# Edge windows issued ahead of x, low part of x built by TensorE, ACT's checks split up, and means shared between ACT and VectorE

## The chip, the cores and the metric

The kernel runs on one core of a Trainium2 chip. The time is the device time of one execution in microseconds; 711.22 us is the median of three runs of the kernel before.

## The reference

A graph layer with 3125 nodes, 128 features and 53125 edges, sorted by destination. Two stages follow each other, each added to x and followed by a layer norm. The first is a pair of convolutions that average over the incoming edges; the second adds messages that are turned by one of three matrices according to the edge's type.

```python
def mean_agg(h): return segment_sum(h[src], dst, num_segments=3125) * deg_inv[:, None]
def sage(h, W_self, W_neigh, b): return h @ W_self + mean_agg(h) @ W_neigh + b

h = relu(sage(x, W_self1, W_neigh1, b1))              # 128 -> 150
x = layernorm(x + sage(h, W_self2, W_neigh2, b2))     # 150 -> 128

scale = (edge_weight + 1) * 0.5                       # for edges of type 1
msgs = sum over r in 0..2 of mask(type == r) * (x[src] @ W[r].T) * (scale if r == 1 else 1)
out = segment_sum(msgs, dst) + x
out = relu((out - running_mean) * rsqrt(running_var + 1e-5) * gamma + beta)
x = layernorm(x + out)
```

## The kernel before

The nodes lie in 25 tiles of 125. Every engine has its own hand-written program; the order on an engine is the order of its code, and semaphores tie the engines together. `Fori` is a loop on the engine, so its body can hold two tiles (index `u`, the buffer).

**The head (0 to 68 us).** A sample of the destinations tells where each tile's edges start (`start_i`). Then each of 25 windows of edges is loaded into `win`, nine by SP, nine by ACT, seven by GpSimd (`window_loads`, L477 to L488); each queue counts on its own semaphore, and `windows_landed` waits for all three. SP issues the load of x ahead of its windows (L505), in one transfer to 125 partitions, and the nine weight loads behind them. From the windows VectorE computes an edge's source tile, whether it is a self edge that is not the last of its destination, and a bucket (L985 to L996); for that it needs `next_step`, the next edge's destination less this one's, which GpSimd subtracts (L648). It then makes one-hot marks (`marks_by_tile`, L1000); TensorE (PE) adds them up to prefixes (L1509), ACT copies these out (L737), VectorE multiplies (L1020), and PE sums the products to ranks (L1524).

Beside this, ACT makes the f16 high part of x (L713, `xhl[:, :, 0:F]`), and GpSimd subtracts it from x (L650, `x_low`); ACT scales the rest by 2048 into the low half of `xhl` after the branch (L775). GpSimd also makes the row numbers 3*src + type (L652, L654). ACT checks that inputs keep within limits: `sum_outside` (L720 to L728) sums, for either sign, what sticks out of a limit, into one column of `outside` each. The two checks of x and the four of `w1s` and `w1n` stand ahead of the prefix copies, those of the other weights, the biases and the edge weights behind them. PE sums the columns (L1529) between the two halves of the rank sums. From all that VectorE makes one flag (L1045 to L1048), on which every engine branches: to the fast program described here, or to a general one.

**The sort (70 to 125 us).** For every tile VectorE makes a one-hot record (`make_record`, L1060 and L1067), up to four ahead of PE, which sorts it with 18 products (`sort_tile`, L1549); ACT copies the result out (`keep_sorted`).

**The first aggregation (125 to 254 us).** For tile t VectorE makes one-hots in two halves (`tile_hot`, L1095), which have one buffer each; PE builds from them the 25 blocks of the adjacency (`build`, L1576); ACT copies these to `adj` in seven copies (L798 to L804); PE multiplies the previous tile's blocks with `xhl` (`aggregate`, L1612), which gives 257 columns: high sums, low sums, degree. VectorE then makes the mean of tile t-2 (`mean`, L1117 to L1131): degree at least 1, reciprocal, its copy to `deg_inv`, low sums times reciprocal times 1/2048, high sums times reciprocal plus that, into one of two buffers `mean_out`. The last of these waits until the buffer's previous mean is stored. SP stores each mean to DRAM (L536); after the last blocks are built it first issues two loads of earlier means back into the freed one-hot buffers (L532), then the last three stores.

**After that** come the first convolution (254 to 306 us, PE in f32, ACT copying its columns), the second aggregation, and the messages, whose gathers GpSimd issues until 682 us.

Of the kernel before, what the change touches and what calls it, by code (L numbers as in the profile page):

```python
# [50 lines left out]
SAMPLE_STRIDE = 17  # L51


def gnn_block(nc, x, edges, edge_rows, dst_samples, ew, w_self1, w_neigh1, b1, w_self2, w_neigh2, b2,
# [38 lines left out]
    with ExitStack() as ctx:  # L93
# [114 lines left out]
        next_step, tripled, rel_row = (cut([ROWS, COLS], I32) for _ in range(3))  # L208
# [17 lines left out]
        x_low = pairs()([P, TILES * F])  # L226
# [85 lines left out]
        next_compared, src_shifted, weights_halved = sem("next_compared"), sem("src_shifted"), sem("weights_halved")  # L312
        low_made, rows_made, tripled_made = sem("low_made"), sem("rows_made"), sem("tripled_made")
# [27 lines left out]
        degree_step = sem("degree_step")  # L341
        mean_stored = sems("mean_stored", 2)
# [98 lines left out]
        def one(t):  # L441
            return bass.ds(t, 1)
# [56 lines left out]
        TILE_HALVES = ((0, 13), (13, TILES))  # L499

        @block.sync
        def _(sp):

            sp.dma_start(sampled_i, dst_samples.rearrange("(p c) -> p c", p=P)).then_inc(DST_IN, 16)
            sp.dma_start(x_sb[:], x.rearrange("(t p) f -> p t f", p=P)).then_inc(X_IN, 16)  # L505
            window_loads(sp, 0, 0, WINDOW_SHARES[0])
            sp.wait_ge(consts, 1)
# [73 lines left out]
            with sp.Else():  # L581
                sp.wait_ge(rank_kept, 1)
                sp.dma_start(g_src_i[:], src.rearrange("(p c) -> p c", p=P)).then_inc(EDGES_IN, 16)
# [25 lines left out]
        def _(pool):  # L609
# [18 lines left out]
            for padded in (w1s[:, H:2 * F], w1n[:, H:2 * F], w2t[:], b1b[:]):  # L628
# [26 lines left out]
            nc.gpsimd.memset(buckets, 0.0).then_inc(buckets_cleared, 1)  # L655
            iota(place_iota, [[1, PLACES], [0, 2]], base=1).then_inc(ident_made, 1)
# [28 lines left out]
            with pool.Else():  # L685
                pool.wait_ge(rank_kept, 1)
                nc.gpsimd.iota(g_node_iota[:], pattern=[[1, N]], base=0, channel_multiplier=0,
# [19 lines left out]
        def _(act):  # L707
# [3 lines left out]
            act.wait_ge(X_IN, 16)  # L711
            act.wait_ge(consts, 1)
# [4 lines left out]

            checked = [0]

            def sum_outside(checks, limit):  # L720

                for sign in (1.0, -1.0):
                    n, width = checks.shape
# [1140 lines left out]
```

## Time and profile before

| | before |
|---|---|
| median of 3 runs (lowest, highest) | 711.22 us (710.95, 711.90) |
| profiled execution | 712.25 us, span 710.6 us |
| PE busy | 593.2 us (83%), weight loads 547.4 us |
| VectorE (DVE) busy | 542.2 us (76%) |
| ACT busy | 377.3 us (53%) |
| GpSimd (POOL) busy | 254.3 us (36%) |

The trace is one execution; "span" is its length on the core, and 1.65 us of its time lie outside. The busy shares are averages over stages with different limits: in the head VectorE's is high and PE's low, in the first aggregation both are above 90%. A row's square brackets give the idle time of the engine before the instruction and what ended it. PE's granted clock is given as a share of 2.4 GHz.

### The profile page before, as it was taken

The page shows a single profiled execution, that of the slowest core. Times are in us where ns is not written, and L with a number is a line of the kernel's source. Part 1 is how long each engine was busy: PE and PEld are TensorE (multiplying, and loading weights), DVE is VectorE, ACT ScalarE, POOL GpSimd, SP SyncE. Part 2 cuts the span into 40 slices and gives each one's busy share as a digit, 9 for nine tenths or more (in the row PEclk, how much of TensorE's full clock was granted, in tenths as well). Part 3 has the DMA queues.
Part 4 walks back from the last instruction along what each step waited for, and adds up shares of the span by engine and source line. Part 5 has one row for each costly group of instructions (what it writes and reads, how often), then busy time and mean ns, then how long its engine had stood idle before and what let it go on. Part 6 is the DMA issues. An engine that isn't in the chain of part 4 may idle for free.

```text
span 710.6 us, 18063 instructions
## 1 busy us (share of the span) xinstructions
PE 593.2 (83%) x5764; PEld 547.4 (77%) x5764; DVE 542.2 (76%) x1161; ACT 377.3 (53%) x1270; POOL 254.3 (36%) x265
## 2 busy tenths in 40 slices
PE   0035666799889899999999899999999999999995
PEld 0024555788888899989999688998889888988895
DVE  1498999899999935556799389787978797878762
ACT  0616221565656646623333776675567556655762
POOL 5440000000000000000000278777777777777771
PEclk9998555699999999999999999999999999999999
DMA  4200000100000020002311211222221222122121
GB/s 114 63 0 21 19 0 0 42 13 15 13 15 15 13 93 21 1 2 64 138 55 55 65 48 42 60 51 59 55 55 48 59 55 52 51 59 56 50 59 33
DMA packets 25994, 30.72 MB, mean 43 GB/s; under 512 B 7041, under 2 KB 21618, under 8 KB 25945
## 3 DMA queue, kind: packets, MB, share of 16 engines
q0 software_dynamic: 7136, 14.49, 7.9%
q1 hardware_dynamic: 17513, 15.17, 6.9%
q8 instruction: 29, 0.48, 0.3%
q10 hardware_dynamic: 1296, 0.42, 0.3%
q14 instruction: 20, 0.16, 0.1%
HBM read 20.70 MB, written 9.36 MB: 42 GB/s over the span
## 4 chain that ended last, share of the span: by engine, by line
POOL 31%; PE 25%; issue 21%; DVE 16%; SPq 2%; DMA 2%; DVEq 1%; ACT 0%; POOLq 0%; PEldq 0%; ACTq 0%
POOL big L675 31%; PE ps L1662 10%; PE ps L1549 4%; DVE pairs L1095 4%; PE ps L1673 2%; DVE big L1067 2%; SPq L481 2%; DVE big L1020 2%; PE ps L1647 1%; PE ps L1648 1%; PE ps L1612 1%; DVE big L1000 1%; DVE big L987 1%; DVE slots L1126 1%; PE ps L1638 1%
## 5 line engine op out<-in xcount | busy, mean ns | idle before, releaser
L768 ACT ACTIVATE big<-ps 125x125 f32<-125x125 f32 (+3 forms) x864 | 266.0, 374 | 103.9 <-PE ps L1576 44.5
L675 POOL DMA_INDIRECT big<-y_table,big x216 | 227.1, 1052 | 125.3 <-issue 125.3
L1718 PE MATMUL ps<-big,x_sb 125*128 125x125 f32 x650 | 125.3, 274 | 0.0
L612 POOL IOTA big<- 128x256 f16 (+4 forms) x6 | 4.7, 802 | 299.3 <-PE ps L1662 298.9
L1718 PEld LDWEIGHTS ps<-big,x_sb 125*128 125x128 f32 x650 | 97.5, 190 | 3.6
L1716 PE MATMUL ps<-big 125*128 125x250 f16 x338 | 91.5, 271 | 6.2 <-ACT big L768 6.2
L1702 PE MATMUL ps<-big 128*128 128x250 f16 x338 | 93.5, 280 | 0.6 <-ACT features L768 0.6
L1095 DVE TENSOR_TENSOR pairs<-slots 128x3584 bf16<-128x3584 f16 (+1 forms) x50 | 92.2, 1886 | 1.6 <-issue 1.5
L1717 PE MATMUL ps<-big 125*128 125x250 f16 x338 | 90.7, 268 | 0.0
L1662 PEld LDWEIGHTS ps<-pairs,big 125*125 (+1 forms) x625 | 69.4, 136 | 8.6 <-issue 3.9
L1612 PE MATMUL ps<-features,big 125*125 125x257 f16 x625 | 74.8, 275 | 0.0
L1703 PE MATMUL ps<-big 128*128 128x125 f16 x338 | 74.5, 221 | 0.0
L1704 PE MATMUL ps<-big 128*128 128x125 f16 x338 | 74.4, 220 | 0.0
L1662 PE MATMUL ps<-pairs,big 125*125 125x256 f16 x625 | 72.0, 273 | 1.6 <-DVE pairs L1162 1.6
L1612 PEld LDWEIGHTS ps<-features,big 125*125 125x125 bf16 x625 | 70.3, 138 | 0.0
L1268 DVE TENSOR_SCALAR big<-big 128x125 f32<-128x125 f32 x216 | 61.6, 346 | 0.0
L1576 PE MATMUL ps<-pairs 128*128 128x125 bf16 x650 | 47.7, 226 | 14.1 <-DVE pairs L1095 14.1
L1740 PE MATMUL ps<-big 128*125 128x128 f32 x432 | 50.7, 274 | 10.4 <-DMA big<-y_table,big 10.4
L1740 PEld LDWEIGHTS ps<-big 128*125 128x125 f32 x432 | 48.4, 187 | 12.6 <-DMA big<-y_table,big 11.5
L1576 PEld LDWEIGHTS ps<-pairs 128*128 128x128 bf16 x650 | 41.4, 101 | 18.7 <-DVE pairs L1095 15.9
L1225 DVE TENSOR_TENSOR big<-big 128x1792 f16<-128x1792 f16 (+1 forms) x26 | 26.7, 1028 | 36.4 <-PE ps L1704 36.4
L1549 PE MATMUL ps<-big 128*128 128x104 f16 (+1 forms) x450 | 34.1, 255 | 23.5 <-DVE big L1067 22.5
(193 smaller groups left out, 990.7 us busy)
## 6 DMA issues: line engine op xcount, KB each, us to landing
y_table<-features SPq DMA_DIRECT2D x25, 187.5 KB
big<-y_table,big POOLq DMA_INDIRECT x216
x_sb<-in_x SPq DMA_DIRECT2D x1, 1562.5 KB
means_dram<-slots SPq DMA_DIRECT2D x25, 62.5 KB
out<-big SPq DMA_DIRECT2D x12, 125.0 KB
pairs<-means_dram SPq DMA_DIRECT2D x1, 687.5 KB
slots_dram<-slots SPq DMA_DIRECT2D x1, 650.0 KB, 3.2
big<-slots_dram SPq DMA_DIRECT2D x1, 650.0 KB, 4.1
```

Source lines behind the costliest of these rows:

```text
L675: pool.indirect_dma_start(out=feat_t[:, u, j * F:(j + 1) * F], out_offset=None, in_=y_table, in_offset=bass.IndirectOffsetOnAxis(ap=idx_t[ ...
L768: copy = lambda o, a: nc.scalar.activation(o, a, ACT.Copy)
L1095: return V.tensor_tensor(both_hot[h].rearrange("p f (g n c) -> p (f g) n c", n=PLACES, c=2), every_place(place_iota, w), by_place(hot_plac ...
L1576: return mm(ps[:, at(s):at(s) + P], s_hot[:, b // 2, :, b % 2], d_hot[:, b // 2, 0:P, b % 2], start=start, stop=stop, skip_group_check=(s ...
L1612: last = mm(bank(6 + u, 0, 2 * F + 1)[0:P, :], adj[:, t, b * P:(b + 1) * P], xhl[:, b, 0:2 * F + 1], start=(b == 0), stop=(b == TILES - 1))
L1662: last = mm(conv_bank(k, 0, 2 * F)[0:P, :], adj[:, one(t), b * P:(b + 1) * P].rearrange("p a n -> p (a n)"), ghl[:, b, :], start=(b == 0), ...
L1702: mm(ps[:, o:o + 2 * P], hot(0), pair, start=True, stop=True)
L1703: mm(ps[:, o + 2 * P:o + 3 * P], hot(0), hot(3)[:, 0:P], start=True, stop=False)
L1716: mm(ps[:, HIGH:HIGH + 2 * P], high, a02[:, at, :], start=first, stop=last)
L1717: mm(ps[:, LOWER:LOWER + 2 * P], lower_part, a02[:, at, :], start=first, stop=last)
L1718: mm(ps[:, FULL:FULL + P], x1_self[:, u, :] if first else x_sb[:, b - 1, :], a1[:, at, :], start=first, stop=last).then_inc(block_used, 1)
L1740: last = mm(ps[0:P, GATHERED:GATHERED + F], dst_t[:, u, j * P:(j + 1) * P], feat_t[:, u, j * F:(j + 1) * F], start=(j == 0), stop=(j == J ...
```

## The change

SP issues its nine windows ahead of x, and x in two transfers, of 112 (`SPREAD`) and of 13 partitions; the weights stay behind x. GpSimd no longer subtracts the next destination (VectorE compares the two instead, `next_differs`) nor the low part of x; it clears `buckets` ahead of the wait for the windows, and makes the row numbers only after `numbers_ready`, near the end of the head. VectorE no longer waits for these before the flag. ACT takes the edge fields first, then x; of the checks, one of x stands ahead of the first prefix copy, those of `w1s` and `w1n` between the two prefix copies, and the other one of x behind both. After the branch PE forms x minus its high part in two banks of PSUM, by an identity and a negative identity, in seven chunks (`LOW_PARTS`: four tiles each, the last one) ahead of the sort, and ACT scales each chunk out. In the first aggregation ACT scales the low sums out (`keep_low`), VectorE adds the high sums and makes the reciprocal, and ACT copies the reciprocal and scales the sum (`keep_mean`); `keep_tile` is the old loop body.

```diff
@@ SP
+            window_loads(sp, 0, 0, WINDOW_SHARES[0])
-            sp.dma_start(x_sb[:], x.rearrange("(t p) f -> p t f", p=P)).then_inc(X_IN, 16)
-            window_loads(sp, 0, 0, WINDOW_SHARES[0])
+            x_rows = x.rearrange("(t p) f -> p t f", p=P)
+            for first, end in ((0, SPREAD), (SPREAD, P)):
+                sp.dma_start(x_sb[first:end], x_rows[first:end]).then_inc(X_IN, 16)
@@ GpSimd
+            nc.gpsimd.memset(buckets, 0.0).then_inc(buckets_cleared, 1)
+            iota(place_iota, [[1, PLACES], [0, 2]], base=1).then_inc(ident_made, 1)
             windows_landed(pool)
-            nc.gpsimd.tensor_tensor(next_step, win_next, win_dst, ALU.subtract).then_inc(next_compared, 1)
-            pool.wait_ge(high_ready, 1)
-            nc.gpsimd.tensor_tensor(x_low.rearrange("p (t f) -> p t f", f=F), x_sb[:], xhl[:, :, 0:F],
-                                    ALU.subtract).then_inc(low_made, 1)
+            pool.wait_ge(numbers_ready, 1)
             nc.gpsimd.tensor_scalar(tripled, win_src, R, None, ALU.mult).then_inc(tripled_made, 1)
@@ ACT, head
-            sum_outside(x_sb[:].rearrange("p t f -> p (t f)"), 0)
-            act.wait_ge(W_IN, 16 * 9)
-            sum_outside(w1s[:], 1)
-            sum_outside(w1n[:], 1)
+            sum_outside(x_flat, 0, signs=(1.0,))
             for h, (first, end) in enumerate(TILE_HALVES):
                 act.wait_ge(prefixes_counted, h + 1)
...
+                if h == 0:
+                    act.wait_ge(W_IN, 16 * 9)
+                    sum_outside(w1s[:], 1)
+                    sum_outside(w1n[:], 1)
+            sum_outside(x_flat, 0, signs=(-1.0,))
@@ ACT, after the branch
+                for c, (first, end) in enumerate(LOW_PARTS):
+                    act.wait_ge(low_built, c + 1)
+                    nc.scalar.activation(
+                        xhl[:, first:end, F:2 * F],
+                        bank(5 + c % 2, 0, (end - first) * F)[0:P, :].rearrange("p (t f) -> p t f", f=F),
+                        ACT.Copy, scale=LOW).then_inc(low_kept, 1)
@@ ACT, first aggregation
+                def keep_low(t, u):
+                    act.wait_ge(sums_ready, t + 1)
+                    nc.scalar.activation(low[:, u, :], bank(6 + u, F, 2 * F)[0:P, :], ACT.Copy, scale=1.0 / LOW).then_inc(low_part, 1)
+                def keep_mean(t, u, fresh=False):
+                    act.wait_ge(degree_step, t * 2 + 2)
+                    act.wait_ge(sums_read, t + 1)
+                    copy(deg_inv[:, one(t)], rstd[:, u:u + 1])
+                    if not fresh:
+                        act.wait_ge(mean_stored[u], (t - u) * 8)
+                    nc.scalar.activation(mean_out[:, u, :], low[:, u, :], ACT.Copy, scale=rstd[:, u:u + 1]).then_inc(mean_ready, 1)
+                with act.Fori(2, TILES // 2) as i:
+                    for u in range(2):
+                        keep_low(i * 2 + (u - 2), u)
+                        keep_tile(i * 2 + u)
+                        keep_mean(i * 2 + (u - 2), u)
@@ VectorE
-            step(V.scalar_tensor_tensor(out=is_self, in0=next_step, scalar=0.0, in1=is_self, op0=ALU.not_equal, op1=ALU.mult))
+            V.tensor_tensor(next_differs, win_next, win_dst, ALU.not_equal)
+            step(V.tensor_tensor(is_self, is_self, next_differs, ALU.mult))
...
                 def mean(t, u, fresh=False):
-                    dve.wait_ge(sums_ready, t + 1)
+                    dve.wait_ge(low_part, t + 1)
+                    if not fresh:
+                        dve.wait_ge(mean_ready, t - 1)
                     V.tensor_scalar(rstd[:, u:u + 1], sums(2 * F, 2 * F + 1), 1.0, None, ALU.max).then_inc(degree_step, 1)
+                    V.tensor_tensor(low[:, u, :], sums(0, F), low[:, u, :], ALU.add).then_inc(sums_read, 1)
                     dve.wait_ge(degree_step, t * 2 + 1)
                     V.reciprocal(rstd[:, u:u + 1], rstd[:, u:u + 1]).then_inc(degree_step, 1)
-                    V.tensor_copy(deg_inv[:, one(t)], rstd[:, u:u + 1])
-                    V.tensor_scalar(low[:, u, :], sums(F, 2 * F), rstd[:, u:u + 1], 1.0 / LOW, ALU.mult, ALU.mult).then_inc(conv_step, 1)
-                    V.scalar_tensor_tensor(out=mean_out[:, u, :], in0=sums(0, F), scalar=rstd[:, u:u + 1], in1=low[:, u, :],
-                                           op0=ALU.mult, op1=ALU.add).then_inc(mean_ready, 1)
@@ PE
+                pe.wait_ge(high_ready, 1)
+                for c, (first, end) in enumerate(LOW_PARTS):
+                    if c > 1:
+                        pe.wait_ge(low_kept, c - 1)
+                    low_bank = bank(5 + c % 2, 0, (end - first) * F)[0:P, :]
+                    mm(low_bank, ident[0:P, 0:P], x_sb[:, first:end, :].rearrange("p t f -> p (t f)"), start=True, stop=False)
+                    mm(low_bank, minus_h[0:P, 0:P], xhl[:, first:end, 0:F], start=False, stop=True).then_inc(low_built, 1)
```

SP's queue at the start of the program, before and then after (`big<-in_edge_rows` is a window, the loop's body holds three):

```order
L504 DMA big<-in_dst_samples 125x25
L505 DMA x_sb<-in_x 125x25x128
L486 UNCONDITIONAL_BRANCH
...
L481 DMA big<-in_edge_rows 128x90
L486 REGISTER_ALU
L486 COMPARE_AND_BRANCH
L508 DMA w1s<-in_L_gnn_W_self 128x150
```

```order
L508 DMA big<-in_dst_samples 125x25
L489 UNCONDITIONAL_BRANCH
...
L484 DMA big<-in_edge_rows 128x90
L489 REGISTER_ALU
L489 COMPARE_AND_BRANCH
L512 DMA x_sb<-in_x 112x25x128
L512 DMA x_sb<-in_x 13x25x128
L514 DMA w1s<-in_L_gnn_W_self 128x150
```

The load of x has moved from ahead of the window loop to behind it, in two pieces, still ahead of the first weight.

PE from the last rank sums over the branch to the first sort tile (`ps<-x_sb,ident` is the new f32 product), before and then after:

```order
L1524 MATMUL ps<-big 128x216 x26
L1533 TENSOR_LOAD flag_i
L1533 ISA x2
L1534 COMPARE_AND_BRANCH
L1553 UNCONDITIONAL_BRANCH
L1553 ISA
L1545 REGISTER_ALU
L1549 MATMUL ps<-big 128x104 x18
```

```order
L1566 MATMUL ps<-big 128x216 x26
L1575 TENSOR_LOAD flag_i
L1575 ISA x2
L1576 COMPARE_AND_BRANCH
L1589 MATMUL ps<-x_sb,ident 125x512
L1590 MATMUL ps<-features,big 125x512
...
L1589 MATMUL ps<-x_sb,ident 125x128
L1590 MATMUL ps<-features,big 125x128
L1603 UNCONDITIONAL_BRANCH
L1603 ISA
L1595 REGISTER_ALU
L1599 MATMUL ps<-big 128x104 x18
```

Fourteen products (seven pairs) now stand between the branch and the first sort tile.

ACT at the end of the first aggregation, from the last tile's block copies to the first convolution's column copy (`slots<-ps 128x2x125`), before and then after (`slots<-slots,rstd` is `keep_mean`'s scaling):

```order
L768 ACTIVATE big<-ps 125x500
L801 REGISTER_ALU
L768 ISA
L768 ACTIVATE big<-ps 125x125
L796 REGISTER_ALU
L796 COMPARE_AND_BRANCH
L768 ACTIVATE slots<-ps 128x2x125 x2
```

```order
L776 ACTIVATE big<-ps 125x500 x6
L776 ACTIVATE big<-ps 125x125
L776 ACTIVATE deg_inv<-rstd 125x1
L832 ACTIVATE slots<-slots,rstd 125x128
L823 ACTIVATE slots<-ps 125x128
...
L776 ACTIVATE deg_inv<-rstd 125x1
L832 ACTIVATE slots<-slots,rstd 125x128
L776 ACTIVATE slots<-ps 128x2x125 x2
```

The means of the last three tiles now stand on ACT ahead of the first column copy.

## Rows read from the trace of the kernel before

**Rows 1.** VectorE's timeline: start, us, engine, line, operation, tiles, [idle before]

```profile
27.74 0.58 DVE L985 TENSOR_SCALAR big<-big 128x450 f32<-128x450 int32 x1 [22.09 <-DMA big<-in_edge_rows]
...
30.13 6.24 DVE L987 TENSOR_SCALAR big<-big 128x450 f32<-128x450 f32 x1
...
37.88 0.38 DVE L989 TENSOR_SCALAR big<-big 128x450 f32<-128x450 f32 x1
...
43.34 6.32 DVE L1000 TENSOR_TENSOR big<-big 128x6084 f16<-128x6084 f16 x2
...
63.81 0.98 DVE L1029 SCALAR_TENSOR_TENSOR big<-big 128x450 f32<-128x450 int32 x1
```

**Rows 2.** Timeline of the SP and the ACT queue, the window loads

```profile
8.27 8.46 SPq L481 DMA_DIRECT2D big<-in_edge_rows  x1
...
8.10 9.54 ACTq L481 DMA_DIRECT2D big<-in_edge_rows  x9
```

**Rows 3.** Windows: five engines' busy time, granted clock, DMA share, GB/s

```profile
8.00:9.00 1.00, 0.00 (x0) 0.00 (x0) 0.00 (x0) 0.00 (x0) 0.09 (x1) 1.00 0.36 109
...
71.00:72.00 1.00, 0.00 (x0) 0.00 (x0) 1.00 (x2) 1.00 (x1) 0.00 (x0) 0.50 0.94 354
```

**Rows 4.** Timeline of GpSimd at 29 us

```profile
29.33 6.78 POOL L650 TENSOR_TENSOR pairs<-x_sb,features 125x3200 f32<-125x3200 f32 x1
```

**Rows 5.** Timeline of ACT, 21 to 66 us

```profile
21.36 2.87 ACT L713 ACTIVATE features<-x_sb 125x3200 f16<-125x3200 f32 x1 [2.20 <-DMA x_sb<-in_x]
...
29.57 2.94 ACT L726 ACTIVATE big<-x_sb,big 125x3200 bf16<-125x3200 f32 x1
...
51.99 0.73 ACT L737 ACTIVATE big<-ps 128x676 f16<-128x676 f32 x1 [13.69 <-PE ps L1509]
...
54.70 0.69 ACT L737 ACTIVATE big<-ps 128x624 f16<-128x624 f32 x1 [1.98 <-PE ps L1509]
...
65.83 0.58 ACT L754 ACTIVATE big<-big 128x450 f16<-128x450 f32 x1 [1.33 <-DVE big L1030]
```

**Rows 6.** Timeline of VectorE at the start of the sort

```profile
70.65 1.36 DVE L1060 TENSOR_TENSOR big<-big 128x2304 f16<-128x2304 f16 x1 [2.36 <-PEq L1539]
...
79.06 1.36 DVE L1060 TENSOR_TENSOR big<-big 128x2304 f16<-128x2304 f16 x1
```

**Rows 7.** Who waited for whom, 140 to 250 us: us in total, times, longest

```profile
ACT big L768 <- PE ps L1576: 37.4, 22, 1.8
PEld ps L1576 <- DVE pairs L1095: 14.0, 21, 0.8
PE ps L1576 <- DVE pairs L1095: 10.5, 21, 0.6
```

**Rows 8.** Timeline of PE, SP's queue and VectorE, first aggregation's tiles and end

```profile
140.17 2.96 PE L1612 MATMUL ps<-features,big 125*125 125x257 f16 x25
...
248.61 5.75 PE L1612 MATMUL ps<-features,big 125*125 125x257 f16 x50
...
248.80 0.66 SPq L532 DMA_DIRECT2D pairs<-means_dram  x2
...
259.02 0.35 DVE L1130 SCALAR_TENSOR_TENSOR slots<-ps,rstd,slots 125x128 f32<-125x128 f32 x1 [3.82 <-DMA means_dram<-slots]
```

**Rows 9.** Chain that ended last, two pieces: start, us, what

```profile
26.00 1.72 DMA big<-in_edge_rows
...
257.82 0.43 PE ps L1648 x2
```

**Rows 10.** Window of 2.7 us, ACT's instructions of line 726 alone

```profile
35.70:38.40 2.70, 2.40 (x9) 1.00 0.01 3
```

**Rows 11.** Windows of 1 us, columns as in rows 3

```profile
131.00:132.00 1.00, 0.07 (x1) 0.08 (x2) 1.00 (x2) 0.62 (x2) 0.00 (x0) 0.50 0.00 0
...
137.00:138.00 1.00, 1.00 (x10) 1.00 (x9) 0.31 (x1) 0.00 (x0) 0.00 (x0) 0.98 0.00 0
```

**Rows 12.** Lines of VectorE, 140 to 250 us: busy us, mean ns, idle

```profile
L1126 DVE TENSOR_SCALAR slots<-ps,rstd 125x128 f32<-125x128 f32 x22 | 7.5, 342 | 0.0
```

More of the change, by code:

```diff
@@ L207, in gnn_block @@
         src_hi, src_1, dst_1, tile_1, in_tile, is_self, half_w, scale = (cut([ROWS, COLS]) for _ in range(8))
-        next_step, tripled, rel_row = (cut([ROWS, COLS], I32) for _ in range(3))
+        next_differs = cut([ROWS, COLS])
+        tripled, rel_row = (cut([ROWS, COLS], I32) for _ in range(2))
         cut = pairs()
@@ L499, in gnn_block @@
         TILE_HALVES = ((0, 13), (13, TILES))
+        LOW_PARTS = [(t, min(t + 4, TILES)) for t in range(0, TILES, 4)]
         @block.sync
@@ L710, in _ @@
             window_loads(act, 1, WINDOW_SHARES[0], WINDOW_SHARES[1])
-            act.wait_ge(X_IN, 16)
-            act.wait_ge(consts, 1)
-            nc.scalar.activation(xhl[:, :, 0:F], x_sb[:], ACT.Copy).then_inc(high_ready, 1)
             windows_landed(act)
@@ L716, in _, with sum_outside @@
             nc.scalar.activation(half_w, win_w, ACT.Copy, bias=0.5, scale=0.5).then_inc(weights_halved, 1)
+            act.wait_ge(X_IN, 32)
+            act.wait_ge(consts, 1)
+            nc.scalar.activation(xhl[:, :, 0:F], x_sb[:], ACT.Copy).then_inc(high_ready, 1)
             checked = [0]
-            def sum_outside(checks, limit):
-                for sign in (1.0, -1.0):
+            def sum_outside(checks, limit, signs=(1.0, -1.0)):
+                for sign in signs:
                     n, width = checks.shape
@@ L772, in _ @@
                 act.sem_inc(blocks_kept, GROUPS)
-                act.wait_ge(low_made, 1)
-                nc.scalar.activation(xhl[:, :, F:2 * F], x_low.rearrange("p (t f) -> p t f", f=F), ACT.Copy,
-                                     scale=LOW).then_inc(pairs_ready, 1)
+                for c, (first, end) in enumerate(LOW_PARTS):
[4 more added lines that the diff above has]
+                        ACT.Copy, scale=LOW).then_inc(low_kept, 1)
+                act.wait_ge(low_kept, len(LOW_PARTS))
+                act.sem_inc(pairs_ready, 1)
                 act.wait_ge(buckets_cleared, 1)
@@ L794, in _, with keep_tile @@
                 act.wait_ge(rows_saved, 48)
-                with act.Fori(0, TILES) as t:
+                def keep_tile(t):
                     for g in range(GROUPS - 1):
@@ L804, in _ @@
                          ps[0:P, 0:P].rearrange("p (a f) -> p a f", a=1)).then_inc(blocks_kept, 1)
+                def keep_low(t, u):
[7 more added lines that the diff above has]
+                        act.wait_ge(mean_stored[u], (t - u) * 8)
+                    nc.scalar.activation(mean_out[:, u, :], low[:, u, :], ACT.Copy,
+                                         scale=rstd[:, u:u + 1]).then_inc(mean_ready, 1)
+                keep_tile(0)
+                keep_tile(1)
+                for t in (2, 3):
+                    keep_low(t - 2, t % 2)
+                    keep_tile(t)
+                    keep_mean(t - 2, t % 2, fresh=True)
+                with act.Fori(2, TILES // 2) as i:
[3 more added lines that the diff above has]
+                        keep_mean(i * 2 + (u - 2), u)
+                keep_low(TILES - 3, 0)
+                keep_tile(TILES - 1)
+                keep_mean(TILES - 3, 0)
+                for t in range(TILES - 2, TILES):
+                    keep_low(t, t % 2)
+                    keep_mean(t, t % 2)
                 act.wait_ge(W_IN, 16 * 9)
```

29 lines of the change are left out of this document (14 added, 15 removed).

## The prediction

> **What bounds the kernel now.** I read the timeline of the head first, then the windows for DMA and clock, then the waits and the lines of the first aggregation, and last its end.
>
> The head. VectorE (DVE) can start on the edge windows at 27.74 us, when the last window has landed [rows 1]. ACT hands out its nine windows in 9.54 us from 8.10 on, so it is done at 17.6; SP's first window sits in the queue for 8.46 us, right behind the one transfer of x [rows 2]. While x runs alone it keeps 0.36 of the DMA engines busy at 109 GB/s [rows 3]. From 27.74 to 43.34 DVE does its field arithmetic, 15.60 us; 6.24 of them are one scalar instruction (L987) whose twin L989 takes 0.38 [rows 1]. It ends when GpSimd's subtraction for the low part of x ends: 29.33 + 6.78 = 36.11 against 30.13 + 6.24 = 36.37 [rows 1, 4]. The mark building starts at 43.34; I call that moment S. ACT waits 13.69 us for PE's first prefixes, so its two checks of x lie in idle time [rows 5].
>
> The sort. DVE starts records at 70.65 and is four records on at 79.06 [rows 6]; it is the bound there.
>
> The first aggregation. PE's blocks waited 10.5 us on DVE's one-hots in 140 to 250 us, its weight loads 14.0 us; ACT idled 37.4 us in 22 pieces, 1.7 us a tile [rows 7]. DVE is the bound, PE is next, at most 0.5 to 0.65 us a tile behind. At the end DVE waits 3.82 us for a store of means, up to 259.02; this store stands in SP's queue behind two loads of means issued at 248.80. PE's sums end at 248.61 + 5.75 = 254.36 [rows 8]. That wait costs nothing now: only DVE holds it, while ACT and PE are already in the first convolution.
>
> **The change part by part.**
>
> Edges ahead of x. SP's loop now meets an empty queue. At ACT's pitch it ends at 8.27 + 9.54 = 17.8, and the last window took 1.72 us from issue to landing [rows 9]. Windows land at about 19.5, bounds 19 to 21, against 27.74: gain **8.2 us**, all on the path.
>
> Where x then lands. x is issued at about 17.8. At the 109 GB/s of before its 1.6 MB take 14.7 us and land near 34.5; at the 354 GB/s that 128-partition stores reach [rows 3] they take 4.5 us and land near 24. The larger piece, of 112 partitions, is nearer to the second row, so I take 26 for both. The Trainium skill, page "DMA: Bandwidth & Descriptors", section "Why a DMA increments its semaphore by 16 and not by 1", says that a transfer is cut over the largest number of engines up to 16 that divides its slowest dimension: 5 for 125, 16 for 112, 13 for 13. By that rule x lands at the fast end and costs nothing. The 0.36 busy share of before agrees roughly with five engines of 16; no run here shows the 112-row piece.
>
> The limit for x: ACT still needs 2.87 for the high part and 3.1 for one check (29.57 and its readout) [rows 5] before the first prefixes arrive, which is at S + 8.65 (51.99 less 43.34). With S near 27.7, worked out below, that is x landed by 30. So x costs 0 if fast; at 34.5, with a second piece and the weights behind it, about 7 us. The weights, now behind x, are wanted by ACT only after that copy; hidden in the first case.
>
> GpSimd off the head. The subtraction and the next-edge comparison leave GpSimd; its integer products wait until the numbers are ready. L987 falls to its twin's 0.38: 5.9. L986, L988, L991 and L996 also ran beside GpSimd; an undisturbed instruction with strided integer input takes 0.98 (L1029, [rows 1]), and the first three are of that kind. I take 2.5 for the four together, bounds 0 and 4. The comparison moves to DVE and adds 1.0. Net **7.4 us**, so S goes from 43.34 to about 27.7.
>
> ACT's checks around its copies. Before, ACT reached the weight copy 1.33 us ahead of DVE's scale [rows 5]. Now one check of x (3.1) stands after the second prefix copy, and the four checks of w1s and w1n, 2.4 us [rows 10], stand in the 1.98 us that ACT waited for that copy [rows 5]: 0.4 over. 3.1 + 0.4 - 1.33 = 2.2 late; some 0.6 of DVE's own work lies between that copy's release and its use. PE's limit sum and, behind it, its second rank sums wait for these checks too; the ranks are wanted only after the branch. The flag comes **1.6 us** later; bounds 0.5 to 3.5.
>
> Low part of x on PE. It is queued ahead of the first sort tile: seven chunks, each one f32 and one f16 matmul of 512 columns, the last of 128. An f32 product of 256 columns takes 0.43 us in the first convolution, at the full clock [rows 9], so 0.86 for 512, and a quarter of it, 0.21, for f16: 1.07 a chunk, 6.7 in all at the full clock, 13.4 at the half clock. The granted clock still stood at 0.50 (the 1.2 GHz level) at the end of the sort and came back to 0.98 (nearly all at 2.4 GHz) at 137 to 138, some 5 us after PE's last idle stretch at 131 to 132 [rows 11]. I take 5 us at the half clock and the rest at full, 9.2 us; bounds 6.7 and 13.4. ACT's seven copies lie beside it, two banks deep. DVE runs four records ahead, 8.41 us (70.65 to 79.06, [rows 6]), then needs the first tile sorted, at 9.2 + 1.3 (18 f16 products of 104 columns: 0.8 at the full clock by the same price, 1.6 at the half): it stalls **2.1 us**, bounds 0 and 6.5. PE catches up later, being the faster one. GpSimd's two integer instructions now end just as records begin, and may hold DVE as its subtraction held L987: 0.3, bounds 0 and 2.
>
> Means shared. DVE loses the degree copy and two [125x128] instructions, the scaling of the low part at 0.34 us [rows 12] and an addition like it, and gets one plain addition of that size; it also drops one wait on itself: 0.5 to 0.7 a tile. PE then sets the pace: the gain is what PE had waited, between 10.5 and 14.0 [rows 7]; **12 us**. ACT gets three instructions a tile, none wider than 0.35, some 1.0 with their waits, against 1.7 idle: hidden, but with little left. What is queued behind ACT's wait for the sums is the copy of the next tile's blocks, wanted by PE a whole tile later.
>
> The end of that stage. The wait for the stored mean now stands on ACT, ahead of the first convolution's column copies, for which PE waits. The store lands as before, at about the same distance from the loads: 259.02 - 254.36 = **4.7 us**, new on the path; bounds 3 and 7. PE idles meanwhile, and after the shorter gaps of the sort its clock stood at 0.50 [rows 11], so part of the convolution may start at half speed: **2 us**, bounds 0 and 3.
>
> **Sum.** 8.2 + 7.4 - 1.6 - 2.1 - 0.3 + 12 - 4.7 - 2 = 16.9 us less. The profiled execution took 712.25 us, of which 710.6 are span, the median of the runs is 711.22; all terms are differences, so 711.2 - 16.9 = 694.3, say **694**.
>
> **Rivals.**
> 1. The end stall stays off the path or is small (ACT's last mean gets its buffer early, and the clock holds). For it: the store itself moves 64 KB. Against: it is behind two loads which DVE had to wait out. 694 - 6.7 = 687.
> 2. x lands late, in spite of its two pieces: 694 + 7 = 701.
> 3. ACT or the hops between ACT and DVE take the place of DVE as the bound, and the aggregation gains nothing: 706. For it: only 0.7 us a tile stays idle. Against: nothing on ACT is needed within the same tile. Half of it gives 700.
> 4. The change does not do what it says in the head: SP's windows are slow for another reason than x, and land as before: 702.
> 5. PE holds the half clock through the low part: 694 + 4.4 = 698.
> 6. Slower than before. ACT holds PE back in the aggregation: copies of a tile wait behind the low part, this behind the sums. ACT's own work is 4.93 - 1.7 = 3.2 us of the old 4.93 a tile (140.17 to 248.61 is 22 tiles, [rows 8]). To lose all 16.9 us, a tile must cost more than 5.15, that is ACT's three instructions must take over 1.95 us instead of 1.0. At 2.5 us a tile is 5.7: 0.8 x 22 = 17 lost instead of 12 won, 723.
>
> **How the numbers follow.** Forecast 0.50; rival 1 0.15; rival 2 0.09; rival 3 0.10; rival 4 0.05; rival 5 0.06; rival 6 0.05. Only the last ends slower. Within 0.2% (about what a measurement can tell from no change, 1.4 us) would take a chance sum of losses, 0.01 from rival 3 with others. Faster 0.94, same 0.01, slower 0.05. The range 685 to 703 takes in rivals 1, 2, 4 and 5, half of rival 3, and the bounds of the clock and of the end stall taken singly.
>
> **What would show it.** Right: DVE's first field instruction near 19.5 and mark building near 27 to 28; L987's successor at 0.4 us; the flag about 14 us earlier; PE's low part 8 to 10 us long, DVE idle about 2 us after four records; PE's wait for one-hots in the aggregation nearly gone; ACT idle some 4.5 us for the means' store just before its first column copy, and PE with it. Wrong: windows still landing after 24 us; ACT's high part later than 31; ACT without idle time in the aggregation; no wait before the first column copy.

## The result, and the profile after

The changed kernel takes **692.13 us** (median of four runs, 691.06 to 692.72) against 711.09 us (709.95 to 711.90): ratio 0.9733, 95% interval 0.9713 to 0.9752. The forecast was 694. The terms below are read from the two profiled executions, 712.25 and 691.06 us, spans 710.6 and 689.5. They lie 21.1 us apart, the medians 19.0; the 2 us between are the spread of single executions (712.25 is the slowest of the kernel before, 691.06 the fastest of the changed one).

| us from the start of the span | before | after | earlier by |
|---|---|---|---|
| VectorE's first field instruction | 27.74 | 19.64 | 8.10 |
| marks begin (S) | 43.34 | 27.40 | 15.94 |
| flag | 68.14 | 52.98 | 15.16 |
| fifth record | 79.06 | 67.42 | 11.64 |
| first one-hots of the aggregation | 125.33 | 113.68 | 11.65 |
| PE's last sums end | 254.36 | 227.41 | 26.95 |
| first column copy of the convolution | 254.69 | 232.41 | 22.28 |
| VectorE's first instruction in the convolution | 259.34 | 237.91 | 21.43 |
| end | 710.6 | 689.5 | 21.1 |

VectorE's timeline after, head and start of the sort (columns as in [rows 1]; PEq and SPq are the queues of PE and SP, and "issue" stands for idle time whose end no other engine explains):

```profile
19.64 1.29 DVE L1033 TENSOR_SCALAR big<-big 128x450 f32<-128x450 int32 x1 [14.28 <-DMA big<-in_edge_rows]
...
21.86 0.39 DVE L1035 TENSOR_SCALAR big<-big 128x450 f32<-128x450 f32 x1
...
27.40 6.32 DVE L1048 TENSOR_TENSOR big<-big 128x6084 f16<-128x6084 f16 x2
...
52.98 0.14 DVE L1094 TENSOR_SCALAR flag_i<-flag_f 1x1 int32<-1x1 f32 x1
55.48 1.75 DVE L1106 TENSOR_TENSOR big<-big 128x2304 f16<-128x2304 f16 x1 [2.36 <-PEq L1581]
...
67.42 1.36 DVE L1106 TENSOR_TENSOR big<-big 128x2304 f16<-128x2304 f16 x1 [3.04 <-PE ps L1599]
```

L1035 is the instruction that took 6.24 in [rows 1] (L987 there). The first line is new in another way: 1.29 instead of 0.58 in [rows 1]; the experiments on GpSimd come back to it. The last line is the stall behind the low part of x.

SP's queue and ACT after, same view:

```profile
7.97 10.02 SPq L484 DMA_DIRECT2D big<-in_edge_rows  x9
...
18.20 4.24 SPq L512 DMA_DIRECT2D x_sb<-in_x  x2
...
29.22 2.87 ACT L722 ACTIVATE features<-x_sb 125x3200 f16<-125x3200 f32 x1 [6.50 <-DMA x_sb<-in_x]
...
35.56 0.73 ACT L740 ACTIVATE big<-ps 128x676 f16<-128x676 f32 x1 [0.53 <-PE ps L1551]
...
51.30 0.56 ACT L762 ACTIVATE big<-big 128x450 f16<-128x450 f32 x1
```

SP is through its windows at 18.0, where [rows 2] show one window alone held for 8.46. x is in use at 29.2, and ACT still waits 0.53 us for the first prefixes: x costs nothing.

PE after the branch, timeline:

```profile
56.80 2.04 PE L1589 MATMUL ps<-x_sb,ident 125*125 125x512 f32 x2 [2.81 <-issue]
...
64.78 1.02 PE L1589 MATMUL ps<-x_sb,ident 125*125 125x512 f32 x2
...
66.13 3.12 PE L1599 MATMUL ps<-big 128*128 128x104 f16 x72
```

Windows of 1 us of the same stretch (columns as in [rows 3]; the granted clock is the third number from the end):

```profile
60.00:61.00 1.00, 1.00 (x3) 0.37 (x2) 1.00 (x2) 0.00 (x0) 0.00 (x0) 0.50 0.00 0
...
62.00:63.00 1.00, 1.00 (x4) 0.49 (x3) 1.00 (x2) 0.20 (x2) 0.00 (x0) 1.00 0.00 0
```

The low part starts 1.3 us after the first record, runs some 5 us at the 1.2 GHz level and the rest at 2.4 GHz, where the f32 product of a chunk takes 1.02 us instead of 2.04, and ends near 66.2: 9.4 us.

Who waited for whom inside the first aggregation after, 130 to 217 us, answering [rows 7]:

```profile
ACT slots L823 <- PE ps L1662: 9.1, 21, 0.5
DVE pairs L1141 <- PE ps L1626: 2.7, 10, 0.3
```

Timeline of its end, answering [rows 8]:

```profile
217.38 2.96 PE L1662 MATMUL ps<-features,big 125*125 125x257 f16 x25
221.66 5.75 PE L1662 MATMUL ps<-features,big 125*125 125x257 f16 x50
221.85 0.66 SPq L538 DMA_DIRECT2D pairs<-means_dram  x2
...
224.15 8.64 SPq L542 DMA_DIRECT2D means_dram<-slots  x3
...
232.10 0.40 ACT L832 ACTIVATE slots<-slots,rstd 125x128 f32<-125x128 f32 x1 [3.68 <-DMA means_dram<-slots]
232.41 0.63 ACT L776 ACTIVATE slots<-ps 128x250 f32<-128x250 f32 x2
232.82 0.79 PE L1688 MATMUL ps<-slots,w1s 128*128 128x125 f32 x2 [4.98 <-ACT slots L776]
```

Windows of 1 us behind it:

```profile
235.00:236.00 1.00, 1.00 (x7) 1.00 (x6) 0.00 (x0) 0.82 (x3) 0.00 (x0) 0.51 0.26 45
236.00:237.00 1.00, 1.00 (x8) 0.94 (x8) 0.00 (x0) 0.38 (x2) 0.00 (x0) 1.00 0.32 92
```

PE waits for nobody between 130 and 217; ACT and VectorE wait for PE. A tile takes 221.66 - 217.38 = 4.28 us. Then the last mean waits for a store, the column copy comes 5.0 us after the sums instead of 0.33, PE idles 4.98 and works at half its clock until 236.

### The profile page after: what moved, and what is told of

Read it like the earlier page. It is cut to its first block, busy times and chain, and to the rows that moved or that the text cites. A ratio compares the mean times of both kernels' runs of the same rounds, so it can differ in the third digit from the quotient of the medians.

```text
span 689.5 us, 18082 instructions
## 1 busy us (share of the span) xinstructions
PE 596.7 (87%) x5785; PEld 550.1 (80%) x5785; DVE 520.7 (76%) x1112; ACT 392.9 (57%) x1351; POOL 245.1 (36%) x263
## 4 chain that ended last, share of the span: by engine, by line
PE 41%; POOL 32%; issue 12%; DVE 6%; DMA 3%; ACT 3%; SPq 1%; POOLq 0%; DVEq 0%; ACTq 0%
POOL big L679 32%; PE ps L1712 10%; PE ps L1662 9%; PE ps L1626 5%; PE ps L1599 3%; PE ps L1723 2%; ACT big L731 2%; DVE big L1113 2%; PE ps L1697 2%; PE ps L1698 2%; DMA means_dram<-slots 1%; PE ps L1589 1%; PE ps L1688 1%; PE ps L1689 1%; PE ps L1691 1%
## 5 line engine op out<-in xcount | busy, mean ns | idle before, releaser
L776 ACT ACTIVATE big<-ps 125x125 f32<-125x125 f32 (+4 forms) x864 | 264.8, 375 | 64.2 <-PE ps L1754 17.8
L776 ACT ACTIVATE slots<-ps 128x125 f32<-128x125 f32 (+6 forms) x125 | 26.0, 247 | 37.5 <-PE ps L1599 36.9
L1626 PE MATMUL ps<-pairs 128*128 128x125 bf16 x650 | 43.8, 225 | 3.6 <-DVE pairs L1141 3.6
L1599 PE MATMUL ps<-big 128*128 128x104 f16 (+1 forms) x450 | 31.1, 243 | 16.5 <-DVE big L1113 15.8
## 6 DMA issues: line engine op xcount, KB each, us to landing
means_dram<-slots SPq DMA_DIRECT2D x25, 62.5 KB
```

What stands on the lines that cost most here:

```text
L776: copy = lambda o, a: nc.scalar.activation(o, a, ACT.Copy)
L1626: return mm(ps[:, at(s):at(s) + P], s_hot[:, b // 2, :, b % 2], d_hot[:, b // 2, 0:P, b % 2], start=start, stop=stop, skip_group_check=(s ...
```

## The experiments

Times are medians; 0.9733 is the changed kernel's ratio to before, and differences between kernels are taken from the ratios, times 711 us. The diffs show what matters of an edit; `...` stands for what is left out, and the other engines' side of an edit is not shown.

**The stall at the end of the aggregation: third_mean, store_first.** The first gives the last mean a buffer of its own, the second moves one store:

```diff
-        mean_out = slots(...)([P, 2, F])
+        mean_out = slots(...)([P, 3, F])
...
-                    keep_mean(t, t % 2)
+                    keep_mean(t, t % 2, fresh=(t == TILES - 1), own=(t == TILES - 1))
```

> The changed kernel with a third buffer for the mean of the last tile, so that ACT's last scaling waits for no store. Theory (the stall at the end of the first aggregation is on the path): ACT's first column copy follows the end of PE's sums by about 0.4 us instead of 5.0, PE's idle 4.98 us there are gone, and so are about 1.1 us at a lower clock behind it: 692.1 - 4.7 - 1.1 = 686.3, the convolution's later parts all about 5.8 us earlier. Rival (the next wait takes its place: the loads of means, issued at the same moment, land no sooner): PE waits for them instead, less than 1 us gained, 691 to 692.

```diff
+                store_mean(TILES - 3, 0)
                 load_means(0)
                 load_means(1)
-                for t in range(TILES - 3, TILES):
+                for t in range(TILES - 2, TILES):
                     store_mean(t, t % 2)
```

> The changed kernel with the third last mean stored ahead of the two loads of means instead of behind them, so the loads are issued some 2.3 us later. Theory (the store landed 7.9 us after its issue because the two loads stand before it): it lands about 2 us after its issue at 224.15, ACT's wait of 3.68 us is gone; PE's first turned mean then waits up to 2.3 us for its load instead: 692.1 - 2.4 = 689.7 or better. Rival (the landing of a store takes that long by itself, with blocks and stores of the whole stage in flight): ACT still waits 3 us or more, and PE's wait for the later load comes on top, 692 to 694.

third_mean took 685.73 us (0.9651, 0.9635 to 0.9667), 5.8 less than the changed kernel. store_first took 686.63 (0.9673, 0.9656 to 0.9690), 4.3 less. Timelines, third_mean and then store_first:

```profile
229.05 0.39 ACT L832 ACTIVATE slots<-slots,rstd 125x128 f32<-125x128 f32 x1
229.34 0.63 ACT L776 ACTIVATE slots<-ps 128x250 f32<-128x250 f32 x2
...
233.34 0.29 DVE L1197 TENSOR_TENSOR x_sb<-ps,x_sb 125x128 f32 x1 [4.43 <-ACT pairs L776]
```

```profile
225.13 0.77 SPq L538 DMA_DIRECT2D pairs<-means_dram  x2
...
228.92 0.39 ACT L833 ACTIVATE slots<-slots,rstd 125x128 f32<-125x128 f32 x1
229.78 0.30 PE L1681 MATMUL ps<-ident,x_sb 125*128 125x125 f32 x1 [1.77 <-DMA pairs<-means_dram]
```

Neither kernel's last mean waits. In third_mean the sums end at 228.13 and the column copy follows in 1.2 us, not the 0.4 expected: the last mean's own hops remain. VectorE's first instruction in the convolution (L1197) comes 5.2 us after the sums, against 10.5 in the changed kernel and 5.0 before. In store_first the same store is there in time, and PE waits 1.77 us for the loads that now come later. So the store was slow for the two loads ahead of it in the queue, and the stall with the lower clock behind it, 5.3 us at this place, was on the path.

**Where the low part of x is made: low_spread, low_on_gpsimd.** The first makes one chunk in the middle of each trip of four sort tiles; the second gives the subtraction back to GpSimd, with none of it on PE:

```diff
+                low_chunk(TILES - 1, 1, 6)
...
                 with pe.Fori(0, SORT_TRIPS) as i:
                     for k in range(SORTED):
                         sort_tile(i * SORTED + k, k)
+                        if k == 1:
+                            pe.wait_ge(low_kept, i + 1)
+                            low_chunk(i * 4, 4, 5)
```

> The changed kernel with the low part of x spread over the sort: one short chunk ahead of it, then one chunk of four tiles in the middle of each trip of four sort tiles. Theory (the low part in one piece ahead of the sort makes VectorE wait 3.04 us, and PE has idle time inside the sort): that wait is gone, the first one-hots of the aggregation begin about 3.0 us earlier, 692.1 - 3.0 = 689.1. Rival (PE becomes the bound of the sort, since a chunk takes 2.1 us at the lower clock): VectorE waits a little in each of six trips, less than 1 us gained, 691 to 693.

```diff
             windows_landed(pool)
+            pool.wait_ge(high_ready, 1)
+            nc.gpsimd.tensor_tensor(x_low..., x_sb[:], xhl[:, :, 0:F], ALU.subtract).then_inc(low_made, 1)
             pool.wait_ge(numbers_ready, 1)
```

> The changed kernel with the low part of x back on GpSimd (one f32 subtraction of 125x3200, right behind ACT's high part, so from about 32.1 to 38.9 us) and none on PE. Theory (GpSimd's subtraction holds only a one-input f32 instruction such as the one that took 6.24 us before; in this stretch VectorE runs f16 marks, f16 comparisons and f16 products): flag as in the changed kernel at about 53.0, and the 3.04 us wait in the sort is gone, 692.1 - 3.0 = 689. Rival (it holds whatever VectorE runs): some instruction of VectorE between 32 and 39 us takes until the subtraction ends, the flag comes 3 to 6.8 us later, less 3.0 in the sort, 692 to 696.

low_spread took 688.47 us (0.9694, 0.9676 to 0.9712), 2.8 less; VectorE waits for PE nowhere in its sort, and its first one-hots begin at 111.07 instead of 113.68, though its flag was 0.5 us later in this execution:

```profile
111.07 3.69 DVE L1144 TENSOR_TENSOR pairs<-slots 128x3584 bf16<-128x3584 f16 x2
```

low_on_gpsimd took 693.28 us (0.9758, 0.9737 to 0.9779), 1.8 more, which the intervals do not tell from nothing; its trace decides. Its timeline:

```profile
27.41 6.32 DVE L1046 TENSOR_TENSOR big<-big 128x6084 f16<-128x6084 f16 x2
...
31.86 7.78 POOL L658 TENSOR_TENSOR pairs<-x_sb,features 125x3200 f32<-125x3200 f32 x1 [11.23 <-ACT features L725]
33.65 6.14 DVE L1052 COPY big<-big 128x450 f16<-128x450 f16 x1
```

A copy of 0.27 us took 6.14 and ended when GpSimd's subtraction did (39.64). The marks, which were running when the subtraction came, took their 6.32 us as ever; GpSimd waited for them instead: from the copy's start to the subtraction's end it is 6.0 us, and the same 6.0 lie between L987's start and the subtraction's end in [rows 1] and [rows 4] (30.13 to 36.11), so I take 6.0 for its own work. My theory that only f32 instructions are held fell; the rival held in its core: here whoever came second waited until the first had ended. The flag came 5.0 us later, the sort gained 3.2 back, and the first one-hots were 1.8 late. The Trainium skill, "SBUF — State Buffer", section "Who interferes with whom", has this as an exclusive lock on a shared pair of ports, for VectorE's copies and one-input scalar forms in their faster modes; the 6.24 us of [rows 1] and the 6.14 here agree.

**How x and the windows land: x_whole, windows_only.** One transfer of 125 partitions, behind the windows; and the kernel before with SP's order alone:

```diff
-            for first, end in ((0, SPREAD), (SPREAD, P)):
+            for first, end in ((0, P),):
```

> The changed kernel with x in one transfer of 125 partitions, still behind the nine windows. Theory (such a transfer moves at the 109 GB/s that it showed alone before, 14.7 us for 1.6 MB): x is used at about 34.5 us instead of 29.2, ACT's first prefix copy comes at 40.5 instead of 35.6, the flag 4 to 5 us later, 696 to 697. Rival (the landing was set by what else was in the queues, not by the split into 112 and 13 partitions): x is used at 29 to 31, within 0.5 us of the changed kernel, 692.

```diff
-            sp.dma_start(x_sb[:], x.rearrange("(t p) f -> p t f", p=P)).then_inc(X_IN, 16)
             window_loads(sp, 0, 0, WINDOW_SHARES[0])
+            for first, end in ((0, 112), (112, P)):
+                sp.dma_start(x_sb[first:end], x_rows[first:end]).then_inc(X_IN, 16)
```

> The kernel before with SP's order alone: the windows ahead of x, x in pieces of 112 and 13 partitions. Theory (the marks begin 15 us earlier, since GpSimd waits for x and no longer meets the field arithmetic; but ACT still wants x ahead of the edge fields and has all its first checks ahead of the prefix copies): marks at 28, GpSimd's subtraction from 32 to 39 holds VectorE's copy, ACT's first prefix copy comes at 42.6, the flag at 58 instead of 68.1: 711.1 - 10 = 701. Rival (only the 8.1 us of the windows arrive): 703. Rival (all of the marks' gain arrives): 695.

x_whole took 696.14 us (0.9797, 0.9781 to 0.9813), 4.6 more; windows_only 701.67 (0.9872, 0.9856 to 0.9889). A window of x_whole, ACT's timeline of it, and windows of the changed kernel (the last two numbers of a window are the DMA share and GB/s):

```profile
26.00:28.00 2.00, 0.00 (x0) 0.00 (x0) 1.90 (x4) 0.00 (x0) 0.00 (x0) 1.00 0.36 109
```

```profile
35.39 2.87 ACT L722 ACTIVATE features<-x_sb 125x3200 f16<-125x3200 f32 x1 [12.77 <-DMA x_sb<-in_x]
```

```profile
20.00:22.00 2.00, 0.00 (x0) 0.00 (x0) 1.97 (x3) 1.99 (x3) 0.64 (x1) 1.00 1.03 270
22.00:24.00 2.00, 0.00 (x0) 0.00 (x0) 1.97 (x3) 0.71 (x1) 0.00 (x0) 1.00 1.19 252
...
26.00:28.00 2.00, 0.00 (x0) 0.00 (x0) 1.90 (x4) 0.00 (x0) 0.00 (x0) 1.00 1.14 82
```

One transfer keeps to 0.36 and 109 GB/s though all windows have landed; in 112 and 13 partitions x reaches 252 to 270. That rate does not last: with the weight loads behind it (from 22.49 on), the queues move only 82 GB/s at 26 to 28, and why is open. From issue to use x takes 11.0 us in two pieces (18.20 to 29.22) and 17.2 in one. Without the split x comes 6.2 us later and the flag 5.5. In windows_only the marks began at 26.93, 16.4 earlier than before, but the flag came at 59.36, only 8.8 earlier. The earlier windows alone also take the instruction of 6.24 us (L987 before, L989 here) out of GpSimd's way (0.38), as the subtraction now waits for x; the copy behind the marks is hit in its place, and the comparisons after it are held too:

```profile
22.24 0.38 DVE L989 TENSOR_SCALAR big<-big 128x450 f32<-128x450 f32 x1
...
31.77 7.41 POOL L652 TENSOR_TENSOR pairs<-x_sb,features 125x3200 f32<-125x3200 f32 x1 [10.27 <-ACT features L715]
...
33.16 6.15 DVE L1008 COPY big<-big 128x450 f16<-128x450 f16 x1
...
39.15 1.80 POOL L654 TENSOR_SCALAR big<-big 128x450 int32<-128x450 int32 x1
39.35 5.24 DVE L1013 TENSOR_TENSOR big<-big 128x450 f16<-128x450 f16 x17
...
41.04 1.39 POOL L656 TENSOR_TENSOR big<-big 128x450 int32<-128x450 int32 x1
...
42.05 1.29 ACT L739 ACTIVATE big<-ps 128x676 f16<-128x676 f32 x2
```

The copy takes 5.9 us more than its 0.27, and the comparisons, beside GpSimd's integer products, 5.24 instead of 3.42. Together that is 7.7 us, and the flag lost 7.6 of the 16.4. ACT's prefix copies came late as well, at 42.05, but VectorE, busy until 44.5, did not wait for them; without GpSimd's hold they would have been the next limit.

**GpSimd's small work: pool_later, pool_at_copy.** Both move its clearing and iota away from the first field instruction:

```diff
             windows_landed(pool)
-            pool.wait_ge(numbers_ready, 1)
+            pool.wait_ge(same_found, 2)
+            nc.gpsimd.memset(buckets, 0.0).then_inc(buckets_cleared, 1)
+            iota(place_iota, ...).then_inc(ident_made, 1)
             nc.gpsimd.tensor_scalar(tripled, ...)
```

> The changed kernel with GpSimd's clearing of buckets, its iota and its two integer products all started when VectorE has issued its f16 comparisons, so beside the long f16 products (two inputs in SBUF). Theory (GpSimd's iota held the first one-input instruction, 1.29 us instead of 0.58, and its last integer product held the first record, 1.75 instead of 1.36): both are back, marks begin 0.7 us earlier, of which ACT's check of x lets 0.5 through, and the record gives 0.4: 692.1 - 0.9 = 691.2. Rival (by the Trainium skill, page SBUF - State Buffer, section Who interferes with whom, an instruction of VectorE with two inputs in SBUF contends with a GpSimd instruction that reads SBUF): the second one issued waits; where that is VectorE's second half of the products, it loses 1.4 to 1.8 us, 692 to 693.

```diff
             windows_landed(pool)
+            pool.wait_ge(buckets_marked, 2)
+            nc.gpsimd.memset(buckets, 0.0).then_inc(buckets_cleared, 1)
+            iota(place_iota, ...).then_inc(ident_made, 1)
             pool.wait_ge(numbers_ready, 1)
```

> The changed kernel with GpSimd's clearing of buckets (2.28 us) and its iota (1.54 us) started when the marks are done, so just ahead of VectorE's one-input f16 copy of 0.27 us; neither reads SBUF. Theory (a one-input instruction of VectorE waits for whatever GpSimd instruction came first, reading or not): the copy takes 2.3 to 3.8 us, the flag comes 2 to 3.5 us later, 694 to 695. Rival (only a GpSimd instruction that reads holds it): the copy takes 0.27 us and the flag comes up to 0.5 us earlier, 691.6.

pool_later took 691.07 us (0.9719, 0.9704 to 0.9734), which does not differ from the changed kernel within the intervals; pool_at_copy 691.04 in one run. Timeline of pool_later:

```profile
19.57 0.56 DVE L1033 TENSOR_SCALAR big<-big 128x450 f32<-128x450 int32 x1 [14.21 <-DMA big<-in_edge_rows]
...
40.45 3.25 POOL L658 TENSOR_SCALAR big<-big 128x450 int32<-128x450 int32 x1
43.79 5.32 POOL L660 TENSOR_TENSOR big<-big 128x450 int32<-128x450 int32 x1
...
47.86 2.01 DVE L1077 SCALAR_TENSOR_TENSOR big<-big 128x450 f32<-128x450 int32 x1
```

The first instruction is back at 0.56, the marks begin 0.8 us earlier and the first record takes 1.36. But GpSimd's products, which read, took 3.25 and 5.32 instead of 1.78 and 1.35 beside VectorE's products of two inputs, and made an instruction of two inputs wait in turn (2.01 instead of 1.01); VectorE's long products took 11.52 instead of 10.81. The flag came at 53.20, no earlier than 52.98: the gain and the loss both came and cancelled. The first record's 0.4 us brought nothing either: VectorE's wait for PE in the sort grew to 3.85, the fifth record began 0.6 later, at 68.05, and the first one-hots 0.6 later, at 114.31. PE's low part, not the first record, sets the fifth. pool_at_copy did not test its question, whether the copy is held: the clearing began at 33.10, just as the copy ended. Its VectorE comparisons, beside GpSimd's clearing, took 3.42 as in the changed kernel, and the flag came at 52.79.

**ACT's chain of checks: check_early.** The two checks of the edge weights move into ACT's wait for x:

```diff
+            sum_outside(win_w, 3)
             act.wait_ge(X_IN, 32)
...
-            for checks, limit in ((w2[:], 1), (w2t[:], 1), (b1a[:], 2), (b1b[:], 2), (win_w, 3)):
+            for checks, limit in ((w2[:], 1), (w2t[:], 1), (b1a[:], 2), (b1b[:], 2)):
```

> The changed kernel with ACT's two checks of the edge weights moved from the end of its checks to the 6.5 us in which it waits for x. Theory (ACT's chain of checks is what makes the flag later, 2.6 us of it are these two): VectorE's wait of 0.69 us for ACT's weights copy is gone, PE's limit sum comes before VectorE's last products end, the flag comes 0.7 us earlier, 691.4. Rival (the flag hangs on VectorE's own work or on the rank sums alone, ACT's chain has slack): flag unchanged, 692.1.

689.90 us (0.9707, 0.9692 to 0.9721). The flag came at 52.16, 0.8 earlier, VectorE's wait for ACT gone:

```profile
52.16 0.14 DVE L1095 TENSOR_SCALAR flag_i<-flag_f 1x1 int32<-1x1 f32 x1
```

Its stall in the sort grew from 3.04 to 3.55, so that the first one-hots came 0.3 earlier; the ratio's 1.8 us goes beyond that, but the intervals allow it to be 0.3. The earlier flag is shown, the size of the gain in the whole is not.

**The means alone: means_only.** The kernel before with `keep_low`, `keep_mean` and the new `mean` of the diff, PE's wait that goes with them (`sums_read`), and nothing else of it.

> The kernel before with the sharing of the means alone. Theory (PE sets the pace of the first aggregation at 4.28 us a tile instead of 4.93, over all 25 tiles, and the stall of 4.7 us with 1.1 us of lower clock at its end belongs to this part): 711.1 - 15.3 + 4.7 + 1.1 = 701.6. Rival (the pace needs another part of the change, such as an earlier or better clocked PE): a tile stays above 4.4 us and the time above 704.

703.28 us (0.9894, 0.9877 to 0.9911). The pace is the same 4.28 us a tile; from first one-hots to the end of the sums it takes 114.61 us against 129.03 before and 113.73 in the changed kernel. The 0.9 more lie in one tile, at a granted clock of 0.83 (the changed kernel has 3.04 us and 0.97 at this place). PE's timeline and a window of means_only:

```profile
134.69 3.92 PE L1642 MATMUL ps<-features,big 125*125 125x257 f16 x25
```

```profile
135.00:140.00 5.00, 5.00 (x52) 4.99 (x51) 3.14 (x6) 2.04 (x7) 0.00 (x0) 0.83 0.00 0
```

The column copy comes 5.1 us after the sums. So the pace needs no other part of the change, and the stall belongs to this part; the expected 701.6 was 1.7 too low.

**Together: all_four, best.** all_four is third_mean, low_spread, check_early and pool_later in one; best has the GpSimd order of pool_at_copy instead.

> The changed kernel with four edits: a third buffer for the last mean, the low part of x spread over the sort, the early check of the edge weights, GpSimd's work beside the long f16 products. Theory (the four places lie one behind the other on the path, so their gains add up): 0.9733 - 0.0082 - 0.0039 - 0.0010 - 0.0013 of the time before, 0.9589, some 682 us. Rival (the gains in the head overlap, or PE's clock gives part of them back): 684 to 685.

> The four edits once more, but with GpSimd's clearing and iota started at the end of the marks (they read nothing) and its two integer products, which read, back behind VectorE's numbers. Theory (in the version before, these two products held an instruction of two inputs on VectorE by 1.06 us and the long products by 0.7): the flag at 51.4 instead of 53.3, the first record 0.4 longer, 682.0 - 1.5 = 680.5. Rival (the rank sums on PE, not VectorE, set the first record by now): 681.5 to 682.

all_four took 681.98 us (0.9600, 0.9587 to 0.9613), best **680.62** (0.9579, 0.9566 to 0.9592). all_four is the sum of the single gains within its interval; the rival's 684 to 685 is out. The flag came at 53.26 and 51.41. In best, 1.6 us earlier one-hots became 0.7 at the end of the sums: its first aggregated tile took 4.51 us, against 3.22 in all_four, as the granted clock stood at 0.50 again from 118 to 121. The intervals of the two just overlap, so the times alone do not show that best is the faster; its flag, 1.85 us earlier, speaks for it. best beats both kernels: 4.2% below before, 1.6% below the changed one.

## Why the prediction was right, point by point

- **Windows, +8.2:** 8.10. Right, and SP's queue shows the reason given.
- **x, 0:** right, but with 0.8 us to spare against the limit of 30: x was in use at 29.2, not 26, and its rate had fallen to 82 GB/s after 26, which I had not foreseen and no run explains. x_whole shows that the two pieces carry this. Rival 2's price of 7 was near: 6.2 us later, 4.6 in the time. The rule of the Trainium skill that the prediction named ("DMA: Bandwidth & Descriptors", section "Why a DMA increments its semaphore by 16 and not by 1") agrees in kind: 109 against 252 GB/s.
- **GpSimd off the head, +7.4:** 15.94 - 8.10 = 7.84. L987's successor is at 0.39. Inside is a loss that I hadn't priced, 0.7 us at L1033, which GpSimd's iota held (pool_later).
- **The flag, -1.6:** 15.94 - 15.16 = -0.78. The weights copy was 1.4 us later against S (51.30 - 27.40 against 65.83 - 43.34), not 2.2: I let the checks between the prefix copies run 0.4 over, but the second copy came no later against S than before. check_early shows that what is left is ACT's.
- **GpSimd's products on the first record, -0.3:** the record took 0.4 longer, but that is no term of its own: PE's low part sets the fifth record, and pool_later, whose first record took 1.36, had the fifth no earlier. What counts is the loss from flag to fifth record, 15.16 - 11.64 = 3.5, for 2.4 in this term and the next together.
- **The stall in the sort, -2.1:** -3.04. The length (9.4 for 9.2) and the 5 us at half clock were right; what failed is its start, which I took at the first record and which was 1.3 us later (56.80 against 55.48): PE idles 2.81 us before it with no other engine named. That this is PE's own path through the branch is my reading. low_spread shows that it was all on the path.
- **Means, +12:** 26.95 - 11.65 = **15.3**, beyond my upper bound of 14.0. This is the term that was mis-sized most. I chose between the blocks' 10.5 and the weight loads' 14.0 of [rows 7]; the pace, 4.93 to 4.28, fits the 0.64 us a tile for which its weight loads waited, and not the blocks' 0.48; that the loads are the reason rests on this match alone. And I took a total of a window with 22 tiles for a stage of 25. 14.0/22 x 25 = 15.9 would have been the bound to take. ACT idled 0.4 us a tile behind it, so rivals 3 and 6 had little margin, as said.
- **The end stall, -4.7:** 5.0 - 0.33 = -4.67. Right, on the path, and of the cause named, as both experiments show. Rival 1, that it stays off the path, is out.
- **The clock behind it, -2:** -0.85 up to VectorE's first instruction of the convolution, -1.2 by the end of the span.

The errors, -0.1, +0.4, +0.8, -0.1, -0.9, +3.3 and +0.8, sum to 4.2 on the profiled pair (21.1 for 16.9). The median moved by 19.0 only, so the forecast of 694 stood 1.9 off, inside the range of 685 to 703. That nearness is in part luck: of the 4.2 us that the terms missed, 3.3 of them in the means, the medians show only 2.1. The mechanisms held, but for the checks between the prefix copies, the start of the low part, the first record as a loss of its own, and the missing price of L1033.

## What to carry to other kernels

Here the gain of a stage was the wait for each tile of whichever queue of the engine waited most, times all tiles of the stage, and not the sum over the window that was looked at. Moving work to an engine moves its waits too: ask of each moved instruction what it waits for at the very end of the loop, and what then stands behind it; a third buffer was worth 5.8 us here. Put an engine's idle stretches to use before its busy ones: PE's gaps in the sort and ACT's wait for x each took work that had cost something elsewhere (3.0 us of stall, 0.8 us at the flag).

## What the runs showed of the hardware

- GpSimd and VectorE can hold each other until an instruction has ended, in either direction: a VectorE copy of 0.27 us took 6.14, a GpSimd product of 1.35 took 5.32.
- A GpSimd instruction that reads nothing can hold VectorE as well: L1033, a scalar instruction of one int32 input, took 1.29 to 1.40 us in the changed kernel and six others with the iota beside it, and ended 0.3 us after the iota in all seven; it took 0.56 to 0.58 in the four kernels that moved the iota. Comparisons of two inputs beside the clearing were not held (3.42 us in pool_at_copy and in best, as without it); beside GpSimd's integer products, which read, they took 5.24 (windows_only).
- A store of 62.5 KB behind two loads in the same queue let ACT go on 7.9 us after its issue (224.15 to 232.10); ahead of them it had landed by 228.92, when it was wanted, 4.2 us after its mean was made (224.71).
- PE's granted clock came back at a different point of the first aggregation (0.97 in the changed kernel and 0.83 in means_only over the 5 us that begin around its first aggregated tile), which moved 0.9 us between kernels that do the same there. In best it rose at 114, fell to 0.50 at 118 after idle stretches of 1.40 and 0.69 us, and rose again at 121.
